# Attention of a small vision tower: two images on 128 partitions, in array tiles, with the class queries apart

### What does this kernel compute?

```python
patches = patchify(x)                                   # [32, 64, 1024]
h = einsum('bld,td->blt', patches, w) + b               # [32, 64, 192]
h = concatenate([broadcast(cls_tok), h], axis=1)        # [32, 65, 192]
def attn(x):                                            # x = layernorm(h)
    q, k, v = proj(wq, bq), proj(wk, bk), proj(wv, bv)  # [32, 12, 65, 16]
    scores = einsum('bhqd,bhkd->bhqk', q, k) / sqrt(16)
    out = einsum('bhqk,bhkd->bhqd', softmax(scores), v)
    return out.reshape(B, S, 192) @ ww.T + bw
h = h + attn(layernorm(h))
# ffn: gate = sigmoid(x @ Wgate.T); each of 16 experts takes its top CAP = 260 tokens,
# silu(xg @ Wg.T) * (xg @ Wu.T) @ Wd.T, scatter-added, plus a shared expert
return h + ffn(layernorm(h))
```

### Which lines change?

Patch queries of two images now lie on 128 partitions (64 of each), and a step of the attention handles a pair of images, two steps to a chunk of four.

- Scores: for each pair of images 12 products of 32 rows (two heads) by 64 queries against 130 columns (two heads' 65 keys), on three row tiles and two column tiles of the array, in three banks. The masked keys shrink from six copies to two.
- Probabilities: one transpose of 128 x 128 for each pair of heads, and one for the class key. One buffer of probabilities instead of two.
- Values and weighing: each product writes 64 partitions, the lower or the upper column tile.
- The class query, which is the same in all images before the keys, is taken out of the patch path: for each chunk one more product for the scores of four images, a softmax over 12 partitions, a transpose by matmul, ten small products and three small VectorE operations, and one output projection for all 32 class tokens at the end.
- The transposes of the probabilities and those of the result share PSUM bank 5, so each waits until the other has been read.
- The loops over chunks are unrolled; the copy of patch tokens by GpSimd and the split of the class values are gone; the rounding of the first expert's weights by ScalarE moves from before the first step into the chunks. The weights are reordered on the host to suit.

In the diff the lines that are taken out are left out where the kernel above shows them.

```diff
--- before.py
+++ after.py
...
+        kT = [sb(f"kT{p}", [DP, DK, GI, SEQ]) for p in range(2)]
+        kblk = [sb(f"kblk{p}", [DP, DK, GI, 2, SEQ]) for p in range(2)]
         vblk = [sb(f"vblk{p}", [128, GI, PAIRS, VW]) for p in range(2)]
+        vcls = sb("vcls", [128, PAIRS, VW])
+        qcls = sb("qcls", [DP, DK, 128])
+        prob = sb("prob", [128, (PAIRS + 1) * 128])
+        top = sb("top", [128, HEADS])
+        probT = sb("probT", [128, PAIRS + 1, 128])
+        rsum = sb("rsum", [128, HEADS])
+        attn = sb("attn", [128, HEADS, HD])
+        attnT = [sb(f"attnT{p}", [DP, DK, CP]) for p in range(2)]
+        ctop = sb("ctop", [HEADS, GI])
+        cprob = sb("cprob", [HEADS, GI, SEQ])
+        csum = sb("csum", [HEADS, GI])
+        crsum = sb("crsum", [HEADS, GI])
...
+        score_b = t["psum"][:, 2 * 512:5 * 512].rearrange("p (g n) -> p g n", g=3)[:, :, 0:4 * SEQ].rearrange(
+            "p g (h k) -> p g h k", h=4)
+        pT_b = t["psum"][:, 5 * 512:5 * 512 + (PAIRS + 1) * 128]
+        aT_b = bank[5][0:DP, 0:DK * 128].rearrange("p (m i) -> p m i", m=DK)
+        av_b = bank[7][:, 0:PAIRS * VW]
+        cs_b = bank[0][:, 0:CT]
+        cT_b = bank[0][:, 0:GI * 16].rearrange("p (b r) -> p b r", b=GI)
+        cav_b = bank[1][0:CHALF, 0:GI * 2 * HEADS].rearrange("p (b f r) -> p b f r", b=GI, f=2)
+        ck_b = bank[1][0:CHALF, 256:256 + 2 * GI].rearrange("p (f b) -> p f b", f=2)
...
+            def values(c):
+                for q in range(2):
+                    if c == 0:
+                        pe.wait_ge(s("q_ready"), q + 1)
+                    elif c >= 2:
+                        pe.wait_ge(s("bank_clear"), 2 * (c - 2) + q + 1)
+                    for i in range(2):
+                        at = c * CT + (2 * q + i) * SEQ + 1
+                        for k in range(DK):
+                            for e in range(2):
+                                last = nc.tensor.matmul(
+                                    proj_b[q][e * 64:(e + 1) * 64, i * DP:(i + 1) * DP], xnT[:, k, at:at + PATCHES],
+                                    wv[:, k, e, :], start=(i == 0 and k == 0), stop=(i == 1 and k == DK - 1),
+                                    skip_group_check=True)
+                    last.then_inc(s("v_done"), 1)
+            def scores(p):
+                c = p // 2
+                if p % 2 == 0:
                     pe.wait_ge(s("q_ready"), 2 * c + 2)
+                    pe.wait_ge(s("kblk_ready"), c + 1)
+                if p:
+                    pe.wait_ge(s("shifted"), p)
                 for m in range(DK):
+                    for g in range(3):
+                        rows = slice(g * 32, (g + 1) * 32)
+                        for i in range(2):
+                            img = 2 * (p % 2) + i
+                            last = nc.tensor.matmul(
+                                score_b[i * 64:(i + 1) * 64, g, 2 * m:2 * m + 2, :].rearrange("p h k -> p (h k)"),
+                                qT[c % 2][rows, m, img * SEQ + 1:(img + 1) * SEQ],
+                                kblk[c % 2][rows, m, img].rearrange("p h k -> p (h k)"),
+                                start=(m == 0), stop=(m == DK - 1), skip_group_check=True)
                 last.then_inc(s("scores_done"), 1)
+            def flip_probs(p):
+                pe.wait_ge(s("exp_ready"), p + 1)
+                if p:
+                    pe.wait_ge(s("probT_ready"), p)
+                    pe.wait_ge(s("attnT_ready"), p)
+                for g in range(PAIRS + 1):
+                    last = nc.tensor.transpose(pT_b[:, g * 128:(g + 1) * 128], prob[:, g * 128:(g + 1) * 128], ident)
+                last.then_inc(s("pT_done"), 1)
+            def weigh(p):
+                c = p // 2
+                pe.wait_ge(s("probT_ready"), p + 1)
+                pe.wait_ge(s("v_ready_lo"), p + 1)
+                pe.wait_ge(s("v_ready_hi"), p + 1)
+                if p:
+                    pe.wait_ge(s("attn_ready"), p)
+                nc.tensor.matmul(av_b, probT[:, PAIRS, :], vcls[:, :, :].rearrange("p g d -> p (g d)"), start=True,
+                                 stop=False, skip_group_check=True)
                 for g in range(PAIRS):
+                    for i in range(2):
+                        last = nc.tensor.matmul(
+                            av_b[i * 64:(i + 1) * 64, g * VW:(g + 1) * VW], probT[:, g, i * 64:(i + 1) * 64],
+                            vblk[c % 2][:, 2 * (p % 2) + i, g, :], start=False, stop=(g == PAIRS - 1),
+                            skip_group_check=True)
+                last.then_inc(s("av_done"), 1)
+            def flip_attn(p):
+                pe.wait_ge(s("attn_ready"), p + 1)
                 rows = attn[:, :, :].rearrange("p h d -> p (h d)")
                 for m in range(DK):
+                    last = nc.tensor.transpose(aT_b[:, m, :], rows[:, m * DP:(m + 1) * DP], ident)
                 last.then_inc(s("aT_done"), 1)
+            def cls_scores(c, free, value):
+                pe.wait_ge(s(free), value)
+                pe.wait_ge(s("k_ready"), 2 * c + 2)
+                if c == 0:
+                    pe.wait_ge(s("qcls_ready"), 1)
                 for m in range(DK):
+                    last = nc.tensor.matmul(cs_b, qcls[:, m, :], kT[c % 2][:, m].rearrange("p b k -> p (b k)"),
+                                            start=(m == 0), stop=(m == DK - 1))
+                last.then_inc(s("cls_scored"), 1)
+            def cls_flip(c, more):
+                pe.wait_ge(s("cls_normal"), c + 1)
+                if more:
+                    pe.wait_ge(s("v_ready_lo"), 2 * c + 3)
+                    pe.wait_ge(s("v_ready_hi"), 2 * c + 3)
+                else:
+                    pe.wait_ge(s("bank_clear"), 2 * c - 1)
+                for b in range(GI):
+                    last = nc.tensor.matmul(cT_b[:, b, :], cfull[:, b].rearrange("p e k -> p (e k)"), ident[:, 0:16],
+                                            start=(b == 0), stop=(b == GI - 1), skip_group_check=True)
+                last.then_inc(s("cT_done"), 1)
+            def cls_weigh(c, more):
+                pe.wait_ge(s("cprobT_ready"), c + 1)
+                if more:
+                    pe.wait_ge(s("v_ready_lo"), 2 * c + 4)
+                    pe.wait_ge(s("v_ready_hi"), 2 * c + 4)
+                else:
+                    pe.wait_ge(s("bank_clear"), 2 * c)
+                flat = vcls[:, :, :].rearrange("p g d -> p (g d)")
+                for f in range(2):
+                    nc.tensor.matmul(ck_b[:, f, :], flat[:, f * CHALF:(f + 1) * CHALF], ckey[:, :], start=(f == 0),
+                                     stop=False, skip_group_check=True)
+                for b in range(GI):
+                    rows = vblk[c % 2][:, b].rearrange("p g d -> p (g d)")
+                    for f in range(2):
+                        last = nc.tensor.matmul(cav_b[:, b, f, :], rows[:, f * CHALF:(f + 1) * CHALF], cprobT[:, b, :],
+                                                start=False, stop=(b == GI - 1 and f == 1), skip_group_check=True)
+                last.then_inc(s("cav_done"), 1)
+            def cls_output():
+                pe.wait_ge(s("clsT_ready"), 1)
+                for m in range(DK):
+                    for f in range(2):
+                        last = nc.tensor.matmul(bank[2 + m][0:DP, 0:IMGS], wo_cls[:, f, m * DP:(m + 1) * DP],
+                                                clsT[:, f, :], start=(f == 0), stop=(f == 1))
+                    last.then_inc(s("cls_out_done"), 1)
...
+            queries(0)
+            values(0)
+            stay_awake(nc, t, bank[6], 6)
+            scores(0)
+            stay_awake(nc, t, bank[6], 10)
+            for c in range(CHUNKS):
+                more = c + 1 < CHUNKS
+                p = 2 * c
+                flip_probs(p)
+                scores(p + 1)
+                if more:
+                    if c == 0:
+                        for q in range(2):
+                            pe.wait_ge(s("v_ready_lo"), q + 1)
+                            pe.wait_ge(s("v_ready_hi"), q + 1)
+                    keys(c + 1)
+                weigh(p)
+                if more:
+                    queries(c + 1)
+                    cls_scores(c, "q_ready", 2 * c + 3)
+                else:
+                    cls_scores(c, "cprobT_ready", c)
+                flip_attn(p)
+                flip_probs(p + 1)
+                if more:
+                    scores(p + 2)
+                if c:
+                    output(c - 1)
+                weigh(p + 1)
+                if more:
+                    values(c + 1)
+                cls_flip(c, more)
+                flip_attn(p + 1)
+                cls_weigh(c, more)
             stay_awake(nc, t, bank[6], 4)
+            output(CHUNKS - 1)
+            cls_output()
             stay_awake(nc, t, bank[6], 8)
...
+            exponent(0)
+            for c in range(CHUNKS):
+                more = c + 1 < CHUNKS
```

(201 more changed lines are left out.)

311 lines of the change are left out of this document (117 added, 194 removed).

### Where does the old version spend its time?

How to read it: one execution, slowest core, us unless ns; L and a number is a source line. 1 busy time by engine, 2 the same in 40 slices (tenths; PEclk the granted TensorE clock), 3 DMA queues, 4 the chain that set the end, 5 groups by cost and what they waited for, 6 DMA issues and landing times. The chain is left out here.

```text
span 616.0 us, 12854 instructions
## 1 busy us (share of the span) xinstructions
PE 567.8 (92%) x4582; PEld 490.8 (80%) x4582; DVE 414.6 (67%) x816; ACT 331.8 (54%) x793; POOL 335.5 (54%) x197
## 2 busy tenths in 40 slices
PE   4999979999999999998999799999999999999980
PEld 4988745777777776576889779999999999999970
DVE  2344465777777777396666518888888888888830
ACT  4566226445454444376333236777776666777630
POOL 3666152234432380243222624888888888888644
PEclk9999989999999999999999989999999999999995
DMA  7439400000000000002401144667666666666211
GB/s 264 138 135 282 185 1 1 1 2 2 0 0 0 0 0 2 0 1 54 110 22 28 36 162 152 183 166 192 183 176 177 174 173 173 175 176 174 36 17 14
DMA packets 47822, 58.00 MB, mean 94 GB/s; under 512 B 31532, under 2 KB 40172, under 8 KB 45740
## 3 DMA queue, kind: packets, MB, share of 16 engines
q1 hardware_dynamic: 13484, 49.57, 23.8%
q0 software_dynamic: 34304, 7.99, 9.6%
HBM read 50.23 MB, written 7.06 MB: 93 GB/s over the span
## 5 line engine op out<-in xcount | busy, mean ns | idle before, releaser
L1495 POOL DMA_INDIRECT y_out<-f_y,f_ids_out x48 | 114.0, 2376 | 28.6 <-issue 16.0
L901 POOL DMA_INDIRECT got<-table,ids x48 | 88.4, 1841 | 33.0 <-issue 16.9
L345 POOL TENSOR_TENSOR b_kblk<-b_kT,s_headmask 96x1536 f32<-96x1536 f32 x15 | 41.7, 2781 | 86.5 <-ACT b_kT L518 86.5
L1308 PE MATMUL psum<-d_hi,f_hid_hi 128*87 128x192 f32 (+1 forms) x288 | 73.3, 254 | 0.0
L1308 PE MATMUL psum<-d_lo,f_hid_hi 128*87 128x192 f32 (+1 forms) x288 | 72.5, 252 | 0.0
L1308 PE MATMUL psum<-d_hi,f_hid_lo 128*87 128x192 f32 (+1 forms) x288 | 72.3, 251 | 0.0
L1282 PE MATMUL psum<-f_x_hi,gu_hi 128*128 128x260 f32 x192 | 64.4, 335 | 0.9 <-ACT f_gate L1374 0.7
L1432 DVE TENSOR_TENSOR gu_lo<-gu_raw,gu_hi 128x768 fp32r<-128x768 f32 x60 | 56.2, 957 | 5.6 <-ACT gu_hi L1338 5.0
L1453 DVE TENSOR_TENSOR f_hid<-f_gate,psum 128x260 f32<-128x260 f32 x96 | 40.5, 424 | 28.6 <-PE psum L1282 23.2
L1338 ACT ACTIVATE gu_hi<-gu_raw 128x768 fp32r<-128x768 f32 x60 | 50.2, 837 | 17.5 <-PE psum L1308 17.5
L1282 PE MATMUL psum<-f_x_lo,gu_hi 128*128 128x260 f32 x192 | 54.5, 284 | 0.0
(11 more groups left out here) (183 smaller groups left out, 1580.4 us busy)
## 6 DMA issues: line engine op xcount, KB each, us to landing
gu_raw<-expert_gu_in SPq DMA_DIRECT2D x16, 1536.0 KB, 8.3
d_raw<-expert_d_in SPq DMA_DIRECT2D x16, 576.0 KB, 6.7
a_raw<-patches_in SPq DMA_DIRECT2D x16, 512.0 KB, 4.1
table<-rows SPq DMA_DIRECT2D x3, 680.0 KB
y_out<-d_base SPq DMA_DIRECT2D x20, 78.0 KB
a_tok_w<-tok_w_in SPq DMA_DIRECT2D x1, 768.0 KB, 4.5
got<-table,ids POOLq DMA_INDIRECT x48
y_out<-f_y,f_ids_out POOLq DMA_INDIRECT x48, 6.7
```

The costliest lines, as they stand in the source:

```text
L345: eng.tensor_tensor(kblk[par][:, m, :, 0:HH * PATCHES].rearrange("p b (h k) -> p b h k", h=HH), kT[:, m, :, 1:SEQ].unsqueeze(2).broadcast_ ...
L901: nc.gpsimd.indirect_dma_start(out=t["got"][p][0:n, b, :], out_offset=None, in_=table, in_offset=bass.IndirectOffsetOnAxis(ap=t["ids"][p][ ...
L1308: last = nc.tensor.matmul(down_b[b][0:n, :], xt[:, f, slots], wt[:, f, :], start=(f == 0 and i == 0), stop=(f == FET - 1 and i == 2), skip ...
L1495: nc.gpsimd.indirect_dma_start(out=out, out_offset=bass.IndirectOffsetOnAxis(ap=ids_out[p][0:n, b:b + 1], axis=0), in_=y[p][0:n, b, :], in ...
```

### What were the times without the change?

| | |
|---|---|
| median of 3 runs | 617.35 us |
| the profiled execution, its own time | 617.84 us |
| its span | 616.0 us |
| PE busy | 567.8 us (92%) |
| DVE busy | 414.6 us (67%) |
| ACT busy | 331.8 us (54%) |
| POOL busy | 335.5 us (54%) |
| mean granted TensorE clock | 0.979 |

### What did the forecast say?

TensorE's own sequence was taken to bound steady attention. A net 0.8 us a chunk, 6 us in all, plus about 5 us at the start gave 607 us, range 588 to 641, with faster at 0.55.

### Did it help?

New time over old: 1.0219, so slower.

The changed kernel takes 632.17 us (median of 4 runs) against 617.88 us for the kernel before on the same chip: ratio 1.0219, 95% interval 1.0185 to 1.0253. It is slower, by about 14 us, clear of the noise; whether by more than 2% the interval leaves open. One of the four runs took 645.25 us, at a mean granted clock of 0.908, and is not in the ratio. The profiled execution took 630.89 us, its span is 629.1 us.

The account below looks back on a forecast made before the run.

Parts of the forecast that it names:

- TensorE sets the pace in steady attention: Steady attention: TensorE is busy 24.91 of 25 us, VectorE 19.64, so only shortening TensorE's own sequence counts.
- the change saves 0.8 us of the 18.9 us of a chunk: Steady chunk of four images: 3.8 us gained on products, about 3 us given back, net 0.8 us, 6 us in all.
- What the scores, the weighing and the values took before: Old chunk on TensorE: scores 4 x 1.3 us, weighing with class product 4 x 1.43, values 2 x 1.35, together 13.6 us.
- the scores were put at 3.0 us a chunk: Changed kernel's score products: about 0.12 us for each 130-column product, 3.0 us a chunk.
- the weighing was put at 2.4 us: Changed kernel's weighing: 0.071 us a product, so 1.7 us a chunk, plus 0.7 for the class key.
- the values at 1.5: Changed kernel's value products on TensorE: 1.5 us a chunk.
- The class path was put at 2.9 us: New class-query work on TensorE each chunk: four 260-column instructions and 28 small ones, 2.9 us.
- What the waits, the single buffers and the change of tiles take back: Each chunk: transposes, values and class products wait for copy-outs, residual and copies, and tile modes change; about 3 us lost.
- the tiles overlap: Tiled fp32 products: the second instruction overlaps the next tile's first, so about one instruction's time for each product.
- the start gains 5 us: Before the first scores at 94.8 us: value copies, rounding and six-fold keys go from there, gaining about 5 us.
- the worst case: Tiles don't overlap: scores, weighing and values cost 12.5 us instead of 6.9 a chunk, making 650 us; slower overall had 0.35.
- the clock of 0.83 ahead of the first scores: Stretch before the first scores at 94.8 us: TensorE has gaps, clock 0.83; part of the grounds for the 5 us gain.

### Why was the prediction wrong?

The main cause of the slower time is TensorE's clock. The changed kernel runs its attention with the granted clock at 0.59 to 0.91 in five of six stretches of 25 us, alternating between 2.4 and 1.2 GHz, where the kernel before had 1.00. With the class products widened from 12 and 16 columns to 48 and 64, and TensorE's longest waits filled with dummy products, the same kernel kept 1.00 from 100 to 250 us and took 605.75 us; with the same fillers and the narrow class products it took 636.48 us. So 30.7 us hang on the clock, about twice the 14.3 us by which the change is slower. The rows agree in size: a chunk that had half the clock for 20.5 us took 8.7 us longer (26.9 against 18.2), and the changed kernel has half the clock for 64.9 us in all, which at that rate is about 28 us, an estimate.

- **That TensorE sets the pace in steady attention** was right. With half the clock for most of it a chunk grew from 18.2 to 26.9 us.
- **That the change saves 0.8 us of the 18.9 us of a chunk** was right in its sum, at full clock: 18.2 us, 0.7 us saved, and steady over five chunks in a row where the clock was held. That is luck in part, as its terms were off and made up for each other. What the scores, the weighing and the values took before was put at 13.6 us a chunk, with 1.43 us for each of the four weighings. Only one of the four took that long; the three behind it (from 159.37, 163.81 and 169.55 us) took 0.81 us each, to the start of the next scores. The first of them:

```profile
159.37 0.85 PE L420 MATMUL psum<-b_vblk,b_probT 128*65 128x34 f32 x12
...
160.18 1.47 PE L398 MATMUL psum<-b_kblk,b_qT 96*65 96x390 f32 x4
```

  With three weighings of 0.81 us and one of 1.43, these parts took about 11.7 us, 1.9 less than put. In the changed kernel the scores were put at 3.0 us a chunk and take 1.24 (24 instructions in 0.62 us for each pair of images); the weighing was put at 2.4 us and takes 2.5 (136.33 to 137.59 twice); the values at 1.5 and take 1.47. The class path was put at 2.9 us and takes 3.6: 0.87 for its scores, 0.91 for its transposes, 1.82 for the weighing. Together that is 8.8 us where 9.8 were forecast, a gain of 2.9 instead of 3.8. What the waits, the single buffers and the change of tiles take back was put at 3 us and is about 2.2; the two waits that the trace shows on TensorE are 0.80 and 0.37 us of it.
- **That the tiles overlap** was right, and more so than assumed: the prediction let each product's second instruction overlap the next tile's first, while the trace has 26 ns for each of the score instructions (0.62 us / 24). The Trainium skill, "TensorEngine Tiling (Array Packing)", Key Properties, says that different tiles can load weights and multiply in parallel; this trace agrees.
- **That the start gains 5 us** was right in kind: the first scores come 7.5 us earlier (94.8 to 87.3 us).
- **That the worst case is tiles that don't overlap, with 650 us** named the wrong rival. They overlap. That the clock falls was not among its rivals.
- **The step that failed** is that every term was priced at full clock. The prediction took the clock of 0.83 ahead of the first scores as something the change would cure, which it did (1.00 from 80 to 100 us), and did not ask whether the new sequence would keep the clock that the old one kept. So it forecast a gain, and the change costs 14 us. The forecast of 607 us lies 1 us from what the kernel takes with wide class products and fillers, when the clock is held (605.75 us), and 25 us from what it takes as it was made.
- **What lets the clock fall** in the steady chunks is the narrow class products at the end of a chunk, of 12 and 16 columns: widening them alone gave 616.74 us. With dummy products before and behind them instead, the narrow ones too kept the clock at 1.00 from 80 to 225 us, and the kernel took 622.62 us although it does more. Filling the 0.8 us wait on the shared bank changed nothing for the better (639.94 us). Taking that wait away left lapses in every stretch of the attention (619.7 to 643.6 us over four runs), and its price was not found. The waits have a part at the ends: with the wide products, one lapse each stayed in the first and the seventh chunk, and both went with the fillers. With the narrow ones the same fillers did not help. In the 5 us ahead of the fall at 152 us TensorE is shown busy for 4.95 us, so busy time was no sign of it. The Trainium skill, "TensorE: Matmul & The Clock Gate", What's actually happening, says that the default state is throttled and that activity releases the throttle. The two levels in this trace agree with it; that the clock fell while the profile showed TensorE busy is what these runs add.

What stays open: why some chunks' ends bring a fall and others none, and whether it is the columns that pass through the array, what is written to PSUM (the memory for TensorE's results), or something that goes with both, that makes the difference; the wide products raised them together. The few us by which single runs of one kernel differ (633.89 to 641.62 us for the one with fillers and narrow products) go with the mean clock, and were not followed further.

### What carries over to other kernels?

When a change turns long products into many small ones, read the granted clock of the new stretch before anything else: here small products took the clock from a TensorE that the profile shows as busy, and half the clock for 10 to 20 us at a time, five times, outweighed what the rearrangement saved. Where an instruction takes no longer with more columns, try to stream more through it, even copies that nobody reads; here that cost no time and was worth 15.4 us alone, and 30.7 us with TensorE's longest waits filled. A forecast for a kernel bound by TensorE needs a second sum at the lower clock and a chance for it.

### What was unexpected of the hardware?

- **Tiled products overlap well.** 24 instructions of 32 rows, 64 weights and 130 columns in six tiles, the scores of two images, take 0.62 us at full clock and 1.09 us at half, to the start of the next product. Before, the four instructions of one image, of 96 rows and 390 columns, took 1.31 us so counted (160.18 to 161.49).
- **48 columns cost no more than 12.** 16 instructions with 12 columns start 1.44 us ahead of the next group (149.71 to 151.15), 16 with 48 columns 1.45 us (162.60 to 164.05).
- **A small VectorE operation can stand behind a long GpSimd one.** In the kernel with the wide class products alone, a product of 12 x 4 elements with both inputs in SBUF took 3.09 us, until GpSimd's operation ended, and TensorE waited 3.31 us for what VectorE did after it. Its timeline:

```profile
218.13 3.09 DVE L693 TENSOR_TENSOR b_ckey<-b_cprob,b_crsum 12x4 f32<-12x4 f32 x1
...
218.60 2.60 POOL L785 TENSOR_TENSOR d_lo<-d_raw,d_hi 128x1152 fp32r<-128x1152 f32 x1
...
222.28 2.83 PE L389 MATMUL psum<-s_value_w,xnT 96*64 96x96 f32 x32 [3.31 <-DVE hT L671]
```

  Both end at 221.2. In the kernel before, an operation of 12 x 204 elements with two SBUF inputs took 2.82 us (84.00 to 86.82) beside GpSimd's masking of the keys (83.81 to 86.60). The Trainium skill, "GPSIMD Engine Reference", Specifications, lists GpSimd's SBUF interfaces as shared with VectorE, with contention where a VectorE instruction has two SBUF inputs; the 3.09 and 2.82 us of these two operations agree.
